# Four attentions of a decoder: fills with zeros in place of copied rows, moved ahead; fewer hops, waits and other orders in the head attentions

### What does this kernel compute?

```python
x = x + tanh(g_xattn[0]) * channel_attention(layernorm(x), ctx, ctx)
x = x + tanh(g_ffn[0]) * layer0(layernorm(x))          # self attention (rope, 16 heads of 16), then grouped experts
x = x + tanh(g_xattn[1]) * causal_attention(layernorm(x), ctx, ctx)
x = x + tanh(g_ffn[1]) * experts_choose_tokens(layernorm(x))
x = x + tanh(g_xattn[2]) * top32_attention(layernorm(x), ctx, ctx)
x = x + tanh(g_ffn[2]) * top2_of_8_experts(layernorm(x))
x = x + tanh(g_xattn[3]) * biased_attention(layernorm(x), ctx, ctx)   # 16 heads of 16
x = x + tanh(g_ffn[3]) * top4_of_16_experts(layernorm(x))
```

### What was edited?

Ten copies of x become 17 fills with zeros from a tile on chip: 11 of 2 MB (parts 1 to 3) in the channel attention, issued by ScalarE after its first copy, and 6 of 1 MB (part 0) in the front of a0; the copy of x is cut in eight, in a0's main part. The maxima go from `mTb` into `qr` in four transfers, with no stop in DRAM. In the self front, values come before the next batch is turned and before the keys. VectorE no longer waits for three memsets, the context is loaded two batches ahead and then by ScalarE, the waits for the last stores of the front move into the main part (so `qp` and `kp` move to the front of the memory layout), and TensorE's wait for the zeroed `pO` moves to its first use.

```diff
+            nc.gpsimd.memset(g.zeros[:], 0.0).then_inc(s_none, 1)
...
+def fill_rows(eng, g, p, at, size):
+    into = g.d_rows[p][at:at + size].rearrange("(p e r) d -> p e (r d)", p=P, r=2)
+    eng.dma_start(into, g.zeros[:].unsqueeze(1).broadcast_to(list(into.shape))).then_inc(g.s_filled, 16)
...
                 nc.scalar.copy(ctxT[:], pT[:]).then_inc(s.ctxTc, 1)
+                for p in range(1, 4):
+                    for at in range(0, ROWS_OF_PART[p], 2048):
+                        fill_rows(act, g, p, at, 2048)
...
                 if not self_attn:
-                    load_ctx(0)
+                    for n in range(2):
+                        sp.dma_start(kvT[:, n], batch_of(g.d_ctxT, n)).then_inc(came[n], 16)
                 for n in range(B):
-                    if not self_attn and n + 1 < B:
-                        load_ctx(n + 1)
...
-                for name in "qk":
-                    for u in range(2):
-                        sp.wait_ge(wrote[name][u], NW * B // 2)
...
                     queries(n)
-                    if self_attn and n + 1 < B:
-                        turn_x(n + 1)
+                    if self_attn:
+                        values(n)
+                        if n + 1 < B:
+                            turn_x(n + 1)
                     keys(n)
-                    if not self_attn and n + 1 < B:
-                        turn_x(n + 1)
-                    values(n)
+                    if not self_attn:
+                        if n + 1 < B:
+                            turn_x(n + 1)
+                        values(n)
...
                     if self_attn:
+                        if n < 6:
+                            fill_rows(act, g, 0, 1024 * n, 1024)
...
+                        turned_v(n)
                         if n + 1 < B:
                             turned_x(n + 1)
+                    if not self_attn and 0 < n < B - 1:
+                        act.wait_ge(s.v, n)
+                        act.dma_start(kvT[:, (n + 1) % 2], batch_of(g.d_ctxT, n + 1)).then_inc(came[(n + 1) % 2], 16)
...
-                dve.wait_ge(s.const, 3)
...
-                    wait(sp, mr[u], 32 * (n // 2))
-                    sp.dma_start(d_max[u], mTb[:, u]).then_inc(mw[u], 16)
-                    sp.wait_ge(mw[u], 16 * (n // 2) + 16)
-                    for c in range(2):
-                        rows = a.qr[c * HALF + KR:c * HALF + KM, n % RING]
-                        sp.dma_start(rows, d_max[u].rearrange("(r l c) t -> c r l t", l=2, c=2)[c]).then_inc(mr[u], 16)
+                    for h in range(4):
+                        at = h % 2 * HALF
+                        sp.dma_start(a.qr[at + KR:at + KM, n % RING, h // 2], mTb[3 * h:3 * h + 3, u]).then_inc(mr[u], 16)
+                for one in a.wrote:
+                    sp.wait_ge(one, NW * B // 2)
...
-                        if self_attn and kt == 2 and step < g.fills:
-                            act.dma_start(fills[step][0], fills[step][1]).then_inc(g.s_filled, 16)
+                        if self_attn and kt == 2 and step < B:
+                            act.dma_start(batch(g.d_x, step), batch(g.x, step)).then_inc(g.s_filled, 16)
```

More of the change, by code:

```diff
@@ L143, in prepare @@
 def prepare(nc, g, sem):
-    s_x, s_gate, s_zero, s_one, s_tanh = (sem("prep_" + n) for n in ("x", "gate", "zero", "one", "tanh"))
+    s_x, s_gate, s_zero, s_one, s_tanh, s_none = (sem("prep_" + n) for n in ("x", "gate", "zero", "one", "tanh", "none"))
     with nc.Block() as block:
@@ L164, in _ @@
                                     pattern=[[-1, P]], channel_multiplier=1).then_inc(s_one, 1)
+            nc.gpsimd.memset(g.zeros[:], 0.0).then_inc(s_none, 1)
+            pool.wait_ge(s_none, 1)
         @block.scalar
@@ L414 @@
 KR = 2 * DH
+NW = 16 * 3
 KM = KR + 3
@@ L483, in projecting_heads @@
     wrote = {"q": (s.wq0, s.wq1), "k": (s.wk0, s.wk1)}
+    a.wrote = s.wq0, s.wq1, s.wk0, s.wk1
     came = (s.kv0, s.kv1)
     HC = 64
-    NW = 16 * 3
     def wait(eng, semaphore, value):
@@ L494, in projecting_heads @@
         sb, ps = allocators(nc, ctx)
+        qp, kp = sb(tag + "_qp", [P, 2, 3, NC, S], BF16), sb(tag + "_kp", [P, 2, 3, NC, S], BF16)
         Wq, xnT = sb(tag + "_Wq", [P, NC, NC, P]), sb(tag + "_xnT", [P, NC, S])
@@ L508, in projecting_heads @@
         qf, kf = sb(tag + "_qf", [P, NC, S]), sb(tag + "_kf", [P, NC, S])
-        qp, kp = sb(tag + "_qp", [P, 2, 3, NC, S], BF16), sb(tag + "_kp", [P, 2, 3, NC, S], BF16)
         pX, pC, pQ, pK = (ps(f"{tag}_p{n}", [P, NC, S]) for n in "XCQK")
@@ L530, in _ @@
                     sp.dma_start(dst, src).then_inc(s.load, 16)
-                def load_ctx(n):
-                    wait(sp, s.v, n - 1)
-                    sp.dma_start(kvT[:, n % 2], batch_of(g.d_ctxT, n)).then_inc(came[n % 2], 16)
                 if not self_attn:
-                    load_ctx(0)
+                    for n in range(2):
+                        sp.dma_start(kvT[:, n], batch_of(g.d_ctxT, n)).then_inc(came[n], 16)
                 for n in range(B):
-                    if not self_attn and n + 1 < B:
-                        load_ctx(n + 1)
                     for name, parts, ready, order in (("q", qp, s.qd, Q_ORDER), ("k", kp, s.kd, K_ORDER)):
@@ L630, in values @@
                 def values(n):
-                    if not self_attn:
+                    if self_attn:
+                        pe.wait_ge(s.cTc, n + 1)
+                    else:
                         wait(pe, s.vc, n)
@@ L706, in _ @@
                         turned_x(n + 1)
-                    if not biased:
+                    if causal:
                         turned_v(n)
@@ L816, in attending @@
     self_attn, causal, biased = kind == "self", kind == "causal", kind == "biased"
-    names = ("zero", "S", "used_dve", "used_act", "dve", "pool", "mm", "mw0", "mw1", "mr0", "mr1", "ST", "exp", "pv", "oev", "stats")
+    names = ("zero", "S", "used_dve", "used_act", "dve", "pool", "mm", "mr0", "mr1", "ST", "exp", "pv", "oev", "stats")
     Sems = namedtuple("Sems", names)
     s = Sems(*(sem(f"{tag}m_{n}") for n in names))
-    mw, mr = (s.mw0, s.mw1), (s.mr0, s.mr1)
+    mr = (s.mr0, s.mr1)
     NU = 4 * NT
@@ L867, in attending @@
         sb, ps = allocators(nc, ctx)
-        nm, nr = sb(tag + "_nm", [P, 2, NT, 4]), sb(tag + "_nr", [P, NT, 4])
-        mm, mTb = sb(tag + "_mm", [P, 2, NT, 3, 4], BF16), sb(tag + "_mTb", [12, 2, S], BF16)
         Pb = sb(tag + "_P", [P, 2, 4, S])
         Osb, rd = sb(tag + "_Osb", [P, 2, HG, S]), sb(tag + "_rd", [P, NT, NH])
+        nm, nr = sb(tag + "_nm", [P, 2, NT, 4]), sb(tag + "_nr", [P, NT, 4])
+        mm, mTb = sb(tag + "_mm", [P, 2, NT, 4, 3], BF16), sb(tag + "_mTb", [12, 2, S], BF16)
         On, onT = sb(tag + "_On", [P, NT, D]), sb(tag + "_onT", [P, NC, S])
         pST, pR, pO = ps(tag + "_pST", [P, 2, 2, S]), ps(tag + "_pR", [P, BANKS, S]), ps(tag + "_pO", [P, S])
-        d_max = nc.dram_tensor(f"{tag}_dm", (2, 12, S), BF16, kind="Internal").ap()
         def bank(unit):
             return pR[:, place[unit] % BANKS]
[L879 to L882, removed]
         with nc.Block() as block:
@@ L912, in _ @@
                     m = mm[:, n % 2]
[L913 to L916, removed]
+                    go(nc.gpsimd.tensor_copy(m[:, :, :, 0], nm[:, n % 2]))
+                    go(nc.gpsimd.tensor_tensor(nr[:], nm[:, n % 2], m[:, :, :, 0], ALU.subtract))
+                    go(nc.gpsimd.tensor_copy(m[:, :, :, 1], nr[:]))
+                    nc.gpsimd.tensor_tensor(m[:, :, :, 2], nr[:], m[:, :, :, 1], ALU.subtract).then_inc(s.mm, 1)
                     pool.wait_ge(s.mm, n + 1)
@@ L920, in _ @@
             def _(pe):
-                pe.wait_ge(s.zero, 1)
                 def take(unit):
@@ L962, in turn_maxima @@
                     for t in range(NT):
-                        last = nc.tensor.matmul(o[0:12, t * P:(t + 1) * P], mm[:, n % 2, t].rearrange("p r h -> p (r h)"),
+                        last = nc.tensor.matmul(o[0:12, t * P:(t + 1) * P], mm[:, n % 2, t].rearrange("p h r -> p (h r)"),
                                                 g.identb[:], start=True, stop=True)
@@ L986, in half_step @@
                         if kt == 0 and pair == 0:
-                            pe.wait_ge(mr[n % 2], 32 * (n // 2) + 32)
+                            pe.wait_ge(mr[n % 2], 64 * (n // 2) + 64)
                         wait(pe, s.exp, 2 * (n * NT + kt) + pair - 1)
@@ L1010, in values @@
                     lo = kt * P if causal else 0
+                    if k == 0:
+                        pe.wait_ge(s.zero, 1)
                     pe.wait_ge(s.exp, 2 * k + 2)
@@ L1075, in group_out @@
                     nc.scalar.copy(Osb[:, b % 2, hg], pO[:]).then_inc(s.oev, 1)
+                for one in a.wrote:
+                    act.wait_ge(one, NW * B // 2)
                 for step in range(STEPS):
@@ L1086, in _ @@
                             if what == "turn":
```

(5 more changed lines are left out.)

### Where does the old version spend its time?

How to read it: one execution, slowest core, us unless ns; L and a number is a source line. 1 busy time by engine, 2 the same in 40 slices (tenths; PEclk the granted TensorE clock), 3 DMA queues, 4 the chain that set the end, 5 groups by cost and what they waited for, 6 DMA issues and landing times. The chain is left out here.

```text
span 4061.3 us, 60303 instructions
## 1 busy us (share of the span) xinstructions
PE 3353.1 (83%) x21162; PEld 2138.6 (53%) x21162; DVE 2270.5 (56%) x5445; ACT 1498.4 (37%) x2154; POOL 797.6 (20%) x1084
## 2 busy tenths in 40 slices
PE   5676899979999858999489578759977999957994
PEld 5432223358887735565456344448864333326883
DVE  6666678833124355776511277764336888854334
ACT  0133567722223224665111122213323577733441
POOL 0100000002023310000066300013350000016637
PEclk9887899989999978999599889879998899977997
DMA  3144632112345343332434300013445133225776
GB/s 114 41 123 153 204 117 66 43 76 97 101 161 191 109 117 114 76 82 51 166 67 89 71 16 11 11 71 115 146 137 158 62 67 69 60 78 164 247 208 197
DMA packets 267407, 431.02 MB, mean 106 GB/s; under 512 B 45718, under 2 KB 205782, under 8 KB 264918
## 3 DMA queue, kind: packets, MB, share of 16 engines
q1 hardware_dynamic: 178262, 254.23, 21.9%
q0 software_dynamic: 38912, 92.32, 8.1%
q10 hardware_dynamic: 49952, 80.75, 5.8%
HBM read 269.74 MB, written 186.78 MB: 112 GB/s over the span
## 5 line engine op out<-in xcount | busy, mean ns | idle before, releaser
L1112 DVE TENSOR_REDUCE a_nm<-a_pR 128x1 f32<-128x512 f32 (+3 forms) x1536 | 873.0, 618 | 168.5 <-PE a_pR L949 115.1
L1069 ACT ACTIVATE a_P<-a_pST 128x1024 f32<-128x1024 f32 (+3 forms) x768 | 693.8, 917 | 388.8 <-PE a_pST L976 260.9
L949 PE MATMUL a_pR<-a_kl,a_ql 64*128 64x512 bf16 (+3 forms) x1536 | 549.5, 377 | 37.2 <-DVE a_pO L1101 29.4
L970 PE MATMUL a_pST<-a_ql,a_kl 64*128 64x512 bf16 (+3 forms) x1536 | 426.6, 366 | 45.7 <-DMA a_qr<-a_dm 43.9
L976 PE MATMUL a_pST<-a_qr,a_kr 35*128 35x512 bf16 (+3 forms) x1536 | 420.6, 362 | 0.0
L949 PEld LDWEIGHTS a_pR<-a_kl,a_ql 64*128 64x128 bf16 x1536 | 145.0, 95 | 448.8 <-DVE a_nm L1112 234.8
L1015 PE MATMUL a_pO<-a_P,a_V 128*17 128x512 f32 (+3 forms) x3072 | 371.2, 556 | 1.4 <-ACT a_P L1069 1.3
L913 POOL CAST a_mm<-a_nm 128x16 bf16<-128x16 f32 x96 | 18.8, 196 | 1510.7 <-issue 1017.4
L2651 PE MATMUL m0s_pY<-m0s_W,m0s_hT 128*128 x768 | 177.3, 385 | 0.2 <-issue 0.2
L2110 PE MATMUL m3s_pH<-m3s_W,m3s_xTs 128*128 x704 | 172.8, 389 | 1.7 <-issue 1.6
L976 PEld LDWEIGHTS a_pST<-a_qr,a_kr 35*128 35x128 bf16 x1536 | 140.9, 97 | 58.7 <-issue 5.6
(11 more groups left out here) (541 smaller groups left out, 6621.2 us busy)
## 6 DMA issues: line engine op xcount, KB each, us to landing
a_ql<-a_dq SPq DMA_DIRECT2D x192, 128.0 KB, 3.2
m0s_rows<-expert_rows SPq DMA_DIRECT2D x48, 512.0 KB, 4.1
m3s_rows<-expert_rows SPq DMA_DIRECT2D x88, 256.0 KB, 3.3
expert_y<-m3s_ysb ACTq DMA_DIRECT2D x88, 256.0 KB, 3.6
a_dq<-a_qp SPq DMA_DIRECT2D x72, 256.0 KB, 5.2
a_dk<-a_kp SPq DMA_DIRECT2D x72, 256.0 KB, 2.7
a_kl<-a_dk SPq DMA_DIRECT2D x96, 128.0 KB, 3.3
a_kl<-a_dk SPq DMA_DIRECT2D x192, 64.0 KB, 3.3
```

Of the source, the lines that this page charges most:

```text
L949: last = nc.tensor.matmul(o[:, 0:keys], a.ql[own_rows(j), slot, j // 2, t * P:(t + 1) * P], a.kl[own_rows(j), slot, j // 2, 0:keys], start ...
L970: nc.tensor.matmul(pST[:, pair, j, lo:S], a.kl[own_rows(j), n % RING, pair, kt * P:(kt + 1) * P], a.ql[own_rows(j), n % RING, pair, lo:S], ...
L1069: nc.scalar.activation(Pb[:, k % 2, 2 * pair:2 * pair + 2, lo:S], pST[:, pair, :, lo:S], ACT.Exp, scale=float(DH) ** -0.5).then_inc(s.exp, 1)
L1112: nc.vector.tensor_reduce(nm[:, step % 2, t, j:j + 1], bank(unit)[:, 0:keys], AX.X, ALU.max, negate=True).then_inc(s.used_dve, 1)
```

### What were the times without the change?

| | |
|---|---|
| measured, median of 3 | 4065.87 us (4058.84 to 4065.91) |
| the profiled execution | 4063.03 us, span 4061.3 us, granted clock 0.894 |
| busy | TensorE 3353.1 us (83%), VectorE 2270.5 us, ScalarE 1498.4 us |
| channel attention | 16 to 149 us, ends with VectorE's last sum at about 147 us |
| a0: front, main part | from 148.9 us, from 341.7 us (TensorE then waits 40.9 us in all for `a_qr<-a_dm`) |
| a3: front, main part | from 3036.1 us, from 3179.1 us |
| fills `expert_rows<-in_x` | 10 by ScalarE, 341.5 to 503.4 us, landing 10.0 to 12.5 us after issue |
| `x_kept<-x_all`, 2,048 KB | landing 7.3 us after issue (median of two) |

### What was expected?

TensorE was taken to set the pace in each head attention's front and main part. Gains of about 137 us against a cost of 25 to 45 us took 4066 to about 3,965 us; range 3,905 to 4,015.

### Did it help?

New time over old: 0.9691, so faster.

The changed kernel took 3939.06 us (median of 4, 3937.6 to 3942.21) against 4065.89 us; the ratio is 0.9691, 95% interval 0.9674 to 0.9707: 126.8 us less. The profiled execution has a span of 3940.5 us (before 4061.3) at a granted clock of 0.914 (before 0.894).

The account below looks back on a forecast made before the run.

Parts of the forecast that it names:

- First main part: First head attention's main part: without fills and with one hop fewer, TensorE's 40.9 us wait goes and clock rises; about 60 us.
- Values ahead of the keys in the first front: First front: TensorE's 36.5 us wait for the copy of V, 5.2 us a batch, is freed; about 32 us.
- VectorE freed from waiting for GpSimd's memsets of the tile `kr`: Three fronts: VectorE no longer waits 13.5 us for the memsets; about 9 us in each front, 27 in all.
- the loads then end the wait: Fronts: with the 13.5 us memset wait gone, VectorE waits only until the loads arrive, so about 9 us gained each.
- Earlier context loads, and fronts that no longer end with a wait for their last stores: Earlier loads of the context and the joints without a drain: about 6 us for each attention, 18 in all.
- Fills in the channel attention: Channel attention: 22 MB of fills hold ScalarE 65 us, some 13 before its exp is due; cost about 45 us, with contention.

### Why was the prediction right in the sum and wrong in two of its steps?

The forecast was 3,965 us (3,905 to 4,015), from 137 us of gains and a cost of 25 to 45 us; 3939.06 us was measured. What made the kernel faster: the main part of the first head attention lost 67.7 us, 60.5 of them through the large fills that no longer run in it, and the three fronts lost 84 us together, with 6 us in the causal main part; what it gave back is 36.7 us in the channel attention.

- **First main part, forecast about 60 us: right, 67.7.** It argued that TensorE's 40.9 us of waiting for the row maxima, and the lower clock of that half, came from 3 MB fills. With the old fills put back, and the shorter way of the maxima kept, the part went from 433.0 to 493.5 us, TensorE waited 41.2 us again, and the granted clock of its first 259 us fell from 0.95 to 0.85. With the long way through DRAM put back instead, without fills, the part took 438.9 us. So the fills are 60.5 us and the way about 6. The forecast's two terms, 40.9 us of waiting and 29 us of clock, come to 70 and not to 60. What the way is worth in the causal main part was left out of the sum: putting it back cost 10.0 us there, and the change as a whole gained 6.3.
- **Values ahead of the keys in the first front, forecast about 32 us: right.** A batch went from 20.48 to 15.35 us, seven times 5.13 = 36 us; with the old order put back the front took 190.3 instead of 151.4 us.
- **VectorE freed from waiting for GpSimd's memsets of the tile `kr`, forecast 9 us in each of three fronts: wrong, 2.2 to 2.5 each.** The step that failed is "the loads then end the wait". VectorE's wait is gone, but it then stands still until the two memsets of 5.21 us end, once for 4.46 us, in three operations that overlap, and once for 5.02 us, where such an operation takes 0.17 us without them. With those memsets held back until VectorE had normalised the first batch, the transposes started 6.9 to 8.4 us after the front's start instead of 15.7 to 16.3, held by the last weight, and the kernel took 3919.66 us. The Trainium skill, page "SBUF — State Buffer", section "SBUF: two separate sides", says that GpSimd and those VectorE operations that run in a 2-port mode share a port pair as an exclusive lock, held for a whole instruction. By that rule a short operation waits for a long memset; the trace agrees as far as it goes: the first operation to stand still beside each memset is of one tensor in and one out and ends within 0.1 us of that memset, while sums of two tensors took 0.16 us beside the same memsets. The mode itself is not in the trace.
- **Earlier context loads, and fronts that no longer end with a wait for their last stores, forecast 18 us: mis-sized, about 40.** The fronts of the causal and the third head attention lost 20.7 and 21.9 us, of which 2.2 and 2.5 are the start, and 3 us came at the end of the first front. With the context loaded behind the stores again, these two fronts took 15.0 and 13.1 us longer. The ends show in TensorE's idle time ahead of the main parts, 8.2 and 8.0 us before and 5.1 and 5.0 after, so about 3 us each; no run put them back alone. The forecast had about 6 us for each attention. Behind each wait of 6.1 us for a late batch the same eight products took 6.69 and 6.16 us instead of 3.60, the first group at a granted clock of 0.54, close to the lower of the two levels (0.5, 1.2 GHz), so that a wait cost about 9 us.
- **Fills in the channel attention, forecast 65 us of hold and about 45 us of cost: right in kind, 51.28 and 36.7.** A fill drained in 5.5 us on average, not in the 7.3 us taken from a single store. The forecast's 65 us less the 13 that ScalarE was idle there anyway give 52 and not 45. The hold of ScalarE is only one of two roads. With pieces of 16 KB its issues took 13.87 us and the kernel was no faster (3942.21 us), as VectorE then waited 47.5 us for small parameter loads. What costs the time is that the burst stands ahead of the stage's first exp: spread two behind each turn, the same fills let the stage end at 150.5 us, and the kernel took 3905.37 us.

So the sum came out by luck, because errors met: about 20 us too many for the memsets, some 23 too few for loads and ends of fronts, some 18 too few in the first main part, the values and the causal part together, and a cost that lay within what was allowed.

The Trainium skill, page "DMA: Bandwidth & Descriptors", section "Queues, rings and completion order", says that each transfer engine takes turns between the queues, a whole packet of several descriptors at a time. By that rule a small load waits longer beside larger pieces. The runs agree in direction: the wait for the last parameters is 7.9 us without fills, 15.8 beside pieces of 2 KB and 47.5 beside pieces of 16 KB. They do not show that the size of a piece is the cause, for the depth of the queue changed with it: in pieces of 16 KB all 22 MB were issued by 48 us, in pieces of 2 KB only by 85 us.

### What carries over to other kernels?

A large transfer with nobody waiting for it still has a price: in the stage where it runs, through the small transfers that stand beside it, and in the engine that issues it, once enough pieces are in flight; place it by what the stage waits for next, and in portions, rather than where it fits as a whole. Before a removed wait is counted as gain, look at what the engine does next, and what else is busy then: the wait may come back inside an instruction. And price a wait of TensorE together with the slower products behind it.

### What did the runs show of the hardware that was not expected?

- VectorE operations on 128 x 4 elements stood still for 4.46 us (three that overlap) and 5.02 us (one) beside GpSimd's memsets of 5.21 us, and took 0.16 to 0.17 us without them; sums of two tensors took 0.16 us beside the memsets too.
- Eleven stores of 2 MB in 1,024 pieces each held the issuing ScalarE for 51.28 us; as 128 pieces each, 13.87 us. The first two issues took 1.5 us together, the third 4.0, so the hold began with some 2,000 to 3,000 pieces in flight, an estimate from these three.
- Zeros went from the chip to DRAM at 380 to 401 GB/s in pieces of 2 KB and at 424 to 428 GB/s in pieces of 16 KB; the small loads beside the faster stores came later (a wait of 47.5 us against 15.8).
- Behind a wait of 6.12 us TensorE's next eight products took 6.69 us instead of 3.60, at a granted clock of 0.54.
